# Selective scan: a ring of its own for the raw delta, exponentials of two steps, and another engine for the y bank

## The diff under test

Raw delta gets a ring of its own (`delta`), and GpSimd's scaling reads it and writes `decay`. SyncE's load now waits for the scaling four blocks earlier, and the wait for VectorE moves to GpSimd. ScalarE takes the exponential of two steps in one instruction. Each product waits for TensorE first and for the copy last, and for the exponential only at every second step. The y bank is moved by ScalarE, in two pieces of 256 columns after steps 5 and 9 of the following 16, instead of by VectorE in four.

```diff
--- before.py
+++ after.py
@@ -18,7 +18,7 @@
 BLK=8; RING=4; STEPS=BLK*RING; Y_BLK=16
 DECAY_SCALE=2.0**30; A_LOG_MOST=86.0
 QUAD=4; COLS=32; HRING=16
-Y_STEPS=(5,7,9,11)
+Y_STEPS=(5,9); EXP_PART=2
 PIECES=((1,0,0,5),(2,1,1,6),(3,2,2,7))
 
 CHUNK_LO=(0,43,86,DH); NCH=len(CHUNK_LO)-1; CE=43
@@ -33,7 +33,7 @@
         def sb(name,shape,dt=F32): return ctx.enter_context(nc.sbuf_tensor("ss_"+name,shape,dt))
         def ps(name): return ctx.enter_context(nc.psum_tensor("ss_"+name,[128,512],F32))
         def sem(name): return ctx.enter_context(nc.semaphore("ss_"+name))
-        decay=sb("decay",[128,RING,BLK*DH])
+        delta=sb("delta",[128,RING,BLK*DH]); decay=sb("decay",[128,RING,BLK*DH])
         drive=sb("drive",[128,RING,BLK*DIRS*DH],BF16)
         bstream=sb("bstream",[TROWS,N_STATE,STEPS],BF16)
         bdiag=sb("bdiag",[128,RING,BLK,N_STATE,GROUPS],BF16)
@@ -89,8 +89,8 @@
                 sp.dma_start(bstream[:,:,:], bterm_d[:,:,bass.ds(i*STEPS,STEPS)]).then_inc(b_in,16)
                 for q in range(RING):
 
-                    wait(sp, decayed[-1], at(i,first,STEPS,(q-RING+1)*BLK))
-                    sp.dma_start(decay[:,q,:], delta_d[:, :, bass.ds((i*STEPS+q*BLK)*DH,BLK*DH)]).then_inc(delta_in[q],16)
+                    wait(sp, scaled, at(i,first,RING,q-RING+1))
+                    sp.dma_start(delta[:,q,:], delta_d[:, :, bass.ds((i*STEPS+q*BLK)*DH,BLK*DH)]).then_inc(delta_in[q],16)
                     if first: sp.wait_ge(drive_zero,q+1)
                     if not first: sp.wait_ge(added[-1], i*STEPS+(q-RING+1)*BLK+2)
                     row=0
@@ -140,9 +140,10 @@
 
             def body(i, first):
                 for q in range(RING):
-                    d=decay[:,q,:].rearrange("p (t d) -> p t d",d=DH)
+                    def steps(x): return x[:,q,:].rearrange("p (t d) -> p t d",d=DH)
+                    wait(pool, decayed[-1], at(i,first,STEPS,(q-RING+1)*BLK))
                     pool.wait_ge(delta_in[q], i*16+16)
-                    pool.tensor_tensor(d,d,neg_a[:,:].unsqueeze(1).broadcast_to((128,BLK,DH)),ALU.mult).then_inc(scaled,1)
+                    pool.tensor_tensor(steps(decay),steps(delta),neg_a[:,:].unsqueeze(1).broadcast_to((128,BLK,DH)),ALU.mult).then_inc(scaled,1)
                     drive_columns(i,first,q)
                     if q%2==1: sum_columns(i,first,q//2)
             body(0,True)
@@ -154,7 +155,7 @@
             act.activation(neg_a[:,:],alog_s[:,:],ACT.Exp).then_inc(a_exp,1)
             def exps(i,q,t):
 
-                d=decay[:,q%RING,t*DH:(t+1)*DH]
+                d=decay[:,q%RING,t*DH:(t+EXP_PART)*DH]
                 if t==0: act.wait_ge(scaled,i*RING+q+1)
                 act.activation(d,d,ACT.Exp,scale=DECAY_SCALE).then_inc(decay_ready,1)
             def copy(i,first,s,c):
@@ -162,14 +163,24 @@
                 if s%QUAD==0: wait(act, summed[c], at(i,first,QUADS,(s-HRING)//QUAD+1))
                 act.wait_ge(decayed[c], i*STEPS+s+1)
                 act.activation(flat(hcopy[:,c,(s-1)%HRING,:],c),flat(state[c][(s-1)%2],c),ACT.Copy).then_inc(copied[c],1)
+            def evac_y(i,first,b,k):
+
+                n=b%2
+                if k==0:
+                    wait(act, summed[-1], at(i,first,QUADS,(b+1)*Y_QUADS))
+                    act.wait_ge(y_out[n], (i+b//2+1)*Y_STORE)
+                w=512//len(Y_STEPS)
+                act.activation(ysb[:,n,k*w:(k+1)*w],ybank[n][:,k*w:(k+1)*w],ACT.Copy).then_inc(y_ready,1)
             def body(i,first):
                 for s in range(STEPS):
                     q=s//BLK; t=s%BLK
                     for c in range(NCH):
                         if first and s==0: continue
                         copy(i,first,s,c)
-                    if not (first is None and q==RING-1): exps(i,q+1,t)
-            for t in range(BLK): exps(0,0,t)
+                    b=s//Y_BLK-1
+                    if s%Y_BLK in Y_STEPS and not (first and b<0): evac_y(i,first,b,Y_STEPS.index(s%Y_BLK))
+                    if t%EXP_PART==EXP_PART-1 and not (first is None and q==RING-1): exps(i,q+1,t-EXP_PART+1)
+            for t in range(0,BLK,EXP_PART): exps(0,0,t)
             body(0,True)
             with act.Fori(1,BODIES-1) as i: body(i,False)
             body(BODIES-1,None)
@@ -177,6 +188,7 @@
                 act.wait_ge(summed[c],(L-HRING)//QUAD+1)
                 act.wait_ge(added[c],L+2)
                 act.activation(flat(hcopy[:,c,(L-1)%HRING,:],c),flat(state[c][(L-1)%2],c),ACT.Copy).then_inc(copied[c],1)
+            for k in range(len(Y_STEPS)): evac_y(BODIES-1,None,Y_BODY-1,k)
 
         @block.vector
         def _(dve):
@@ -184,30 +196,19 @@
             dve.tensor_scalar(alog_s[:,:],alog_s[:,:],A_LOG_MOST,None,ALU.min).then_inc(a_clip,1)
 
             for q in range(RING): dve.memset(drive[:,q,:],0.0).then_inc(drive_zero,1)
-            def evac_y(i,first,b,k):
-
-                n=b%2
-                if k==0:
-                    wait(dve, summed[-1], at(i,first,QUADS,(b+1)*Y_QUADS))
-                    dve.wait_ge(y_out[n], (i+b//2+1)*Y_STORE)
-                w=512//len(Y_STEPS)
-                dve.tensor_copy(ysb[:,n,k*w:(k+1)*w],ybank[n][:,k*w:(k+1)*w]).then_inc(y_ready,1)
             def body(i,first):
                 for s in range(STEPS):
                     q=s//BLK; t=s%BLK
                     for c in range(NCH):
-                        if c==0: dve.wait_ge(decay_ready, i*STEPS+s+1)
+                        if s%EXP_PART==0 and c==0: dve.wait_ge(decay_ready, i*(STEPS//EXP_PART)+s//EXP_PART+1)
+                        dve.wait_ge(added[c], i*STEPS+s+2)
                         wait(dve, copied[c], at(i,first,STEPS,s-1))
-                        dve.wait_ge(added[c], i*STEPS+s+2)
                         a=decay[:,q,t*DH+CHUNK_LO[c]:t*DH+CHUNK_LO[c+1]].unsqueeze(1).broadcast_to((128,DIRS,width(c)))
                         op=dve.tensor_tensor(split(state[c][s%2],c),a,split(state[c][(s-1)%2],c),ALU.mult)
                         op.then_inc(decayed[c],1)
-                    b=s//Y_BLK-1
-                    if s%Y_BLK in Y_STEPS and not (first and b<0): evac_y(i,first,b,Y_STEPS.index(s%Y_BLK))
             body(0,True)
             with dve.Fori(1,BODIES-1) as i: body(i,False)
             body(BODIES-1,None)
-            for k in range(len(Y_STEPS)): evac_y(BODIES-1,None,Y_BODY-1,k)
 
         @block.tensor
         def _(pe):
```

## What the kernel has to compute

```python
A = -jnp.exp(A_log.astype(jnp.float32))
def step(h, inp):
    u_i, d_i, b_i, c_i = inp
    dA = jnp.exp(d_i[..., None] * A)
    h = h * dA + (d_i * u_i)[..., None] * b_i[:, None, :]
    y = jnp.einsum('gdn,gn->gd', h, c_i)
    return (h, y)
```

## The kernel as it stood

| what | value |
|---|---|
| time, median of three runs | 7759.19 us |
| time of the profiled execution | 7768.67 us |
| span in the profile | 7766.9 us |
| first and last start of a product of the scan (L203) | 1356.5 and 5395.6 us |
| busy over the span: PE, DVE, ACT, POOL | 6301.9, 5995.9, 4924.6, 3413.1 us |
| busy from 3500 to 3600 us: PE, DVE, ACT, POOL | 82.66, 87.09, 91.96, 55.79 us of 100 |
| granted TensorE clock from 3500 to 3600 us | 0.95 of full speed |
| idle time of DVE before products, ended by PE | 72.6 us in all, 242 times |

### Its profile

How to read it: one execution, slowest core, us unless ns; L and a number is a source line. 1 busy time by engine, 2 the same in 40 slices (tenths; PEclk the granted TensorE clock), 3 DMA queues, 4 the chain that set the end, 5 groups by cost and what they waited for, 6 DMA issues and landing times. The chain is left out here.

```text
span 7766.9 us, 257252 instructions
## 1 busy us (share of the span) xinstructions
PE 6301.9 (81%) x83510; PEld 3167.4 (41%) x83510; DVE 5995.9 (77%) x17280; ACT 4924.6 (63%) x17762; POOL 3413.1 (44%) x2161
## 2 busy tenths in 40 slices
PE   6787867888888888888888888887657898988888
PEld 3443434444444444444444444443543333333444
DVE  6767767888888888988888888887555655656776
ACT  3444534999999999999999999997112333332000
POOL 1311304555555555555555555554543222222555
PEclk7566575999999999999999999998778999999888
DMA  3433526666666666666666666666992000000000
GB/s 82 162 110 117 155 76 195 136 132 133 138 137 136 133 133 132 140 134 135 135 132 132 133 134 134 135 134 141 260 247 75 17 11 14 13 15 20 28 27 26
DMA packets 708072, 869.62 MB, mean 112 GB/s; under 512 B 149648, under 2 KB 583712, under 8 KB 682528
## 3 DMA queue, kind: packets, MB, share of 16 engines
q1 hardware_dynamic: 690464, 850.66, 47.3%
q10 hardware_dynamic: 17408, 16.78, 0.6%
HBM read 615.58 MB, written 251.66 MB: 112 GB/s over the span
## 5 line engine op out<-in xcount | busy, mean ns | idle before, releaser
L203 DVE TENSOR_TENSOR ss_state<-ss_decay,ss_state 128x172 f32<-128x172 f32 (+1 forms) x12288 | 3453.7, 337 | 471.7 <-ACT ss_hcopy L164 176.4
L239 PE MATMUL ss_state<-ss_drive,ss_bdiag 128*32 128x172 bf16 (+1 forms) x49152 | 2903.2, 254 | 647.1 <-DVE ss_state L203 454.4
L164 ACT ACTIVATE ss_hcopy<-ss_state 128x172 f32<-128x172 f32 x12285 | 3291.2, 312 | 96.3 <-DVE ss_state L203 63.4
L239 PEld LDWEIGHTS ss_state<-ss_drive,ss_bdiag 128*32 128x32 bf16 x49152 | 1305.4, 95 | 2357.2 <-DVE ss_state L203 1671.4
L145 POOL TENSOR_TENSOR ss_decay<-ss_decay,ss_neg_a 128x1024 f32<-128x1024 f32 x512 | 1211.3, 2366 | 1787.7 <-DMA ss_decay<-scratch_delta 1787.7
L227 PE MATMUL ss_y<-ss_hcopy,ss_cdiag 128*32 128x172 f32 (+1 forms) x24576 | 1507.5, 323 | 0.0
L159 ACT ACTIVATE ss_decay<-ss_decay 128x128 f32<-128x128 f32 x4096 | 1238.2, 302 | 178.4 <-POOL ss_decay L145 177.3
L132 POOL TENSOR_TENSOR ss_bdiag<-ss_bstream,ss_bmask 48x1024 bf16<-48x1024 bf16 x512 | 967.1, 1889 | 0.0
L378 POOL TENSOR_TENSOR pc_du<-pc_du,pc_dp 128x1024 f32<-128x1024 f32 x128 | 293.1, 2291 | 1028.9 <-ACT pc_dp L432 1028.9
L227 PEld LDWEIGHTS ss_y<-ss_hcopy,ss_cdiag 128*32 128x32 f32 x24576 | 614.2, 112 | 25.5 <-issue 2.7
L877 POOL TENSOR_TENSOR at_ev<-at_v,at_er 128x1024 f32<-128x1024 f32 x128 | 241.5, 1897 | 626.0 <-DVE at_er L933 309.4
(11 more groups left out here) (185 smaller groups left out, 6972.6 us busy)
## 6 DMA issues: line engine op xcount, KB each, us to landing
ss_decay<-scratch_delta SPq DMA_DIRECT2D x512, 512.0 KB, 8.9
scratch_drive<-pc_dp SPq DMA_DIRECT2D x128, 768.0 KB, 3.8
ss_drive<-scratch_drive SPq DMA_DIRECT2D x512, 192.0 KB
ss_drive<-scratch_drive SPq DMA_DIRECT2D x512, 128.0 KB
scratch_y<-ss_ysb SPq DMA_DIRECT2D x1024, 64.0 KB
ss_drive<-scratch_drive SPq DMA_DIRECT2D x512, 64.0 KB
md_ys<-scratch_y SPq DMA_DIRECT2D x128, 256.0 KB, 4.3
md_ys<-scratch_y SPq DMA_DIRECT2D x256, 128.0 KB, 3.9
```

Source lines behind the costliest of these rows:

```text
L164: act.activation(flat(hcopy[:,c,(s-1)%HRING,:],c),flat(state[c][(s-1)%2],c),ACT.Copy).then_inc(copied[c],1)
L203: op=dve.tensor_tensor(split(state[c][s%2],c),a,split(state[c][(s-1)%2],c),ALU.mult)
L239: op=pe.matmul(split(state[c][s%2][rows,:],c),bdiag[:,q,t].rearrange("p n g -> p (n g)")[:,rows],of_chunk(drive[:,q,t*DIRS*DH:(t+1)*DIRS*D ...
```

## Measured

Change in run time: +0.33%.

The changed kernel takes 7785.94 us (median of 20 runs, 7778.11 to 7807.24) against 7760.43 us before (20 runs, 7746.94 to 7780.07). The ratio is 1.0033, with a 95% interval of 1.0026 to 1.0040: a third of a per cent slower.

A forecast was written before the change was run, and what follows sets the result against it. The prediction took VectorE to set the scan's pace: 7759 less 177 (delta stall) less 291 (y copies) plus 240 (y pieces, double exponentials, TensorE waits) gave 7531 us, stated as 7530 us, range 7440 to 7640.

The forecast's parts named there:

- With a separate ring the loads run ahead, and 177 us of waiting go.: In the scan, ScalarE's wait for the scaling, itself late through its delta load: nearly all of 177 us was to go.
- VectorE sets the pace, so 291 us of y copies leave the path.: In the scan, VectorE's products and y copies fill 3745 of about 4040 us; moving the copies saves at most 291 us.
- Y copies on ScalarE cost 512 times 0.2 us.: On ScalarE in the scan, 512 y pieces of 256 columns delay the next state copies, charged 0.2 us each, 100 us.
- Double exponentials cost about 0.1 us more at once, charged at 0.05 us.: On ScalarE in the scan, 2048 two-step exponentials delay the next state copies, charged 100 us in all.
- The order of the waits counts as nothing: At the scan's products, the changed order of waits was given no gain or cost.
- 40 us of new waits for TensorE: In the scan, TensorE's slack shrinks, so new waits for it were charged at 40 us.
- The way to be slower that the prediction named: In the scan, delta stall stays and ScalarE's delays cost 360 us against 291 us: about 7830 us; slower given 0.06.

## Looking back

### Why the prediction was wrong

The prediction was 7530 us, 3% faster; the kernel took 7785.94 us against 7760.43 us.

The main cause is that a body of the scan, old and new, is as long as a circle of loads that the change does not touch. SyncE may load a body's B terms only when GpSimd has finished with those of the body before; that wait stands in its queue ahead of all delta loads of the body; and GpSimd finishes late because it waits for the deltas. In the trace of the changed kernel one turn took 31.99 us with no wait for a computing engine in it other than GpSimd, and a body took 31.76 us on average. The runs show it: with a second slot for the B terms, and otherwise only the loops of SyncE and GpSimd taking two bodies a turn, the changed kernel fell to 7540.12 us, a ratio of 0.9701 to the kernel before. While the circle stood, taking the y copies off ScalarE again left the changed kernel at 7800.35 us; with the second slot the same edit brought 112 us, to 7428.25 us. Why the changed kernel is 25 us slower, 0.2 us a body, and not just level, no run shows.

**"With a separate ring the loads run ahead, and 177 us of waiting go."** Wrong, and the first step that failed. The prediction had named the wait behind GpSimd's work and then treated the ring slot as what holds the loads. ScalarE's wait for the scaling stayed (177.3 us before, 179.0 us after). With only the first delta load of a body moved ahead of SyncE's wait, the old kernel with its single ring lost 183 us (7580.0 against 7763.22 us): the ring was not needed for it, and did not bring it. The size of the stall was read rightly; its removal was put down to the wrong wait.

**"VectorE sets the pace, so 291 us of y copies leave the path."** Wrong, with or without the circle. With the second slot for the B terms the kernel was 112 us faster with these copies on VectorE than on ScalarE. VectorE was busy 82.78 of 100 us in the middle of the scan (3500 to 3600 us, changed kernel), but it is led: a product waits for the copy of the state by ScalarE that frees its buffer. In the changed kernel VectorE waited 475.9 us for those copies where it had been 176.4 us, about as much more as the 291 us that it was spared.

**"Y copies on ScalarE cost 512 times 0.2 us."** Mis-sized: a y piece stretches two steps from 1.79 to 2.05 us, 0.26 us each, 133 us for 512; with the second slot, moving the y bank back to VectorE was worth 112 us.

**"Double exponentials cost about 0.1 us more at once, charged at 0.05 us."** The 0.1 us is right: an exponential of 256 columns takes 411 ns, one of 128 took 302 ns. That is 0.85 ns a column. The Trainium skill, page "ScalarE: Activation LUTs", section "Rules for kernel authors", gives about 0.83 ns an element, which this agrees with, and about 0.3 us on top of it for an instruction whose bias is a pointer operand. These exponentials are given no bias, so no run here shows that part; 302 ns less 128 columns at 0.85 ns leaves about 0.19 us (an estimate). What the double exponentials bring or cost in sum no run took alone. With the y copies left on VectorE, the ring, the double exponentials and the order of the waits together gave 7800.35 against 7763.22 us while the circle stood, and 7575.8 against 7580.0 us where the first delta load of each body stood ahead of SyncE's wait. What the three bring with the circle gone is open.

**"The order of the waits counts as nothing", "40 us of new waits for TensorE".** The waits for TensorE stayed small: 79.0 us, where it was 72.6 us, so 6 us and not 40. The order was perhaps not nothing: where a product waited for a copy, it began 102 ns after the copy's end in the changed kernel and 189 ns in the old one (medians of the traces). What that is worth in sum no run took alone.

**The way to be slower that the prediction named** kept the stall and let ScalarE's delays through in full, for 7830 us. Its first half came true. But the second half did not add up as it thought: beside a circle that sets the length, costs and savings of the other engines both vanish into its waits.

### What to carry to other kernels

When an engine waits once a body, follow the late load back to the instruction that stands ahead of it in the issuing queue, not only to the buffer that it fills: here a wait for a slot of 48 KB held up loads of 512 KB. Ask of each wait in such a queue whether the thing waited for needs the loads behind it; if so it is a circle, its turns set the pace, and work saved elsewhere shows as more waiting. The Trainium skill, page "DMA: Bandwidth & Descriptors", section "Rules for kernel authors", says to issue a transfer early and wait for it late. This case agrees: a second slot for the waited-for tile took the changed kernel from a ratio of 1.0033 to 0.9701, while a ring for the tile behind the wait had left the stall as it was.

### What was not expected of the hardware

Products on VectorE begin before the last one has ended: six products of 0.34 us took 1.62 us together in the changed kernel, 0.26 us from start to start. So VectorE could show 82.78 of 100 us busy although ScalarE's results led it. The kernel that ended fastest put 290 us of copies back on the engine that had seemed full.
